# Ternary weights in pieces of 2048, LayerNorm root by Ln, Exp and one Newton step, high parts first for the first keys, and a new order of work

### What is the reference?

```python
# x (16, 224, 512), ctx_768 (16, 750, 384)
x = x + xattn(layernorm(x), ctx_768, Wq, Wk, Wv, Wo, bo)   # 4 heads of 128, softmax over 750 keys
x = x + ffn(layernorm(x), w_gate, w_up, w_down)

def _layernorm(x, axis=-1, eps=1e-05):
    m = jnp.mean(x, axis=axis, keepdims=True)
    v = jnp.var(x, axis=axis, keepdims=True)
    return (x - m) / jnp.sqrt(v + eps)

def act_quant(x):                       # per row
    scale = 127.0 / jnp.clip(jnp.max(jnp.abs(x), axis=-1, keepdims=True), EPS, None)
    return jnp.clip(jnp.round(x * scale), -128.0, 127.0) / scale
def weight_quant(w):                    # ternary, one scale for the whole matrix
    scale = 1.0 / jnp.clip(jnp.mean(jnp.abs(w)), EPS, None)
    return jnp.clip(jnp.round(w * scale), -1.0, 1.0) / scale
def bitlinear(x, w):
    return act_quant(x) @ weight_quant(w).T

def ffn(x, w_gate, w_up, w_down):       # w_gate, w_up (2048, 512), w_down (512, 2048)
    g = bitlinear(x, w_gate)
    u = bitlinear(x, w_up)
    h = jnp.square(jax.nn.relu(g)) * u
    return bitlinear(h, w_down)
```

### What does the change do?

- PIECE goes from 1024 to 2048, so each matrix has 4 pieces; gate and up are laid out by half of their columns. Sums, roundings and cuts are instructions of twice the length.
- The guess of the LayerNorm root is made by ScalarE, exp(-0.5 ln(var + eps)), with the table of both functions loaded at the start; one Newton step on VectorE follows.
- For the first keys, all high by high products of a 128-row slice come first, then the low parts, each awaited on its own. The load of the second slice of keys is split in two as the first was; the V weight comes in three loads. The first unit of V is ordered likewise.
- The warm-up has 11 products in place of 8, and its operand is set by VectorE in place of GpSimd.
- SEQ and PLAN are ordered anew.

```diff
 ROUND = 1536.0
 
-GUESS = 1597463007.0
-NEWTON = 3
+NEWTON = 1
 
 TILES = B * QT
...
 BY_DMA = tuple(range(TILES - 1))
 
-WARM_UP = 8
+WARM_UP = 11
+
+HALVED = (0, 1)
 
 
 MATS = 3
-PIECE = 1024
...
@@ -76,17 +77,17 @@
 
 SEQ = [
     ("K", 0, 0), ("K", 0, 1), ("K", 0, 2), ("K", 0, 3), ("V", 0, 0), ("V", 0, 1), ("XT", 0, 0), ("XT", 0, 1),
-    ("V", 0, 2), ("Q", 0, 0), ("S", 0, 0, 0), ("S", 0, 0, 1), ("S", 0, 1, 0), ("Q", 0, 1), ("T", 0, 0, 0),
-    ("T", 0, 0, 1), ("S", 0, 1, 1), ("S", 0, 2, 0), ("PV", 0, 0), ("S", 0, 2, 1), ("WS", 0), ("K", 1, 0), ("K", 1, 1),
-    ("T", 0, 1, 0), ("T", 0, 1, 1), ("K", 1, 2), ("PV", 0, 1), ("XT", 1, 0), ("XT", 1, 1), ("S", 0, 3, 0),
-    ("S", 0, 3, 1), ("Q", 1, 0), ("Q", 1, 1), ("T", 0, 2, 0), ("T", 0, 2, 1), ("S", 1, 0, 0), ("S", 1, 0, 1),
-    ("PV", 0, 2), ("T", 0, 3, 0), ("T", 0, 3, 1), ("S", 1, 1, 0), ("S", 1, 1, 1), ("PV", 0, 3), ("T", 1, 0, 0),
-    ("V", 1, 0), ("S", 1, 2, 0), ("WS", 1), ("V", 1, 1), ("K", 1, 3), ("T", 1, 0, 1), ("O", 0, 0), ("V", 1, 2),
-    ("O", 0, 1), ("S", 1, 2, 1), ("PV", 1, 0), ("T", 1, 1, 0), ("T", 1, 1, 1), ("S", 1, 3, 0), ("S", 1, 3, 1),
-    ("PV", 1, 1), ("T", 1, 2, 0), ("T", 1, 2, 1), ("PV", 1, 2), ("WS", 2), ("T", 1, 3, 0), ("T", 1, 3, 1), ("XQ", 0),
-    ("PV", 1, 3), ("XQ", 1), ("G", 0, 0), ("O", 1, 0), ("O", 1, 1), ("G", 1, 0), ("G", 1, 1), ("G", 0, 1),
-    ("G", 0, 2), ("G", 1, 2), ("G", 1, 3), ("XQ", 2), ("G", 0, 3), ("G", 2, 0), ("G", 2, 1), ("XQ", 3), ("G", 2, 2),
-    ("G", 2, 3), ("G", 3, 0), ("G", 3, 1), ("G", 3, 2), ("G", 3, 3), ("D", 0), ("D", 1), ("D", 2), ("HT", 3, 0),
+    ("V", 0, 2), ("Q", 0, 0), ("S", 0, 0, 0), ("S", 0, 0, 1), ("S", 0, 1, 0), ("S", 0, 1, 1), ("Q", 0, 1),
+    ("T", 0, 0, 0), ("T", 0, 0, 1), ("S", 0, 2, 0), ("S", 0, 2, 1), ("PV", 0, 0), ("T", 0, 1, 0), ("T", 0, 1, 1),
+    ("K", 1, 0), ("K", 1, 1), ("WS", 0), ("PV", 0, 1), ("XT", 1, 0), ("XT", 1, 1), ("S", 0, 3, 0), ("S", 0, 3, 1),
+    ("Q", 1, 0), ("Q", 1, 1), ("T", 0, 2, 0), ("T", 0, 2, 1), ("S", 1, 0, 0), ("S", 1, 0, 1), ("PV", 0, 2),
+    ("T", 0, 3, 0), ("K", 1, 3), ("T", 0, 3, 1), ("K", 1, 2), ("PV", 0, 3), ("S", 1, 1, 0), ("S", 1, 1, 1), ("WS", 1),
+    ("V", 1, 0), ("T", 1, 0, 0), ("V", 1, 1), ("S", 1, 2, 0), ("T", 1, 0, 1), ("O", 0, 0), ("S", 1, 2, 1),
+    ("V", 1, 2), ("O", 0, 1), ("PV", 1, 0), ("T", 1, 1, 0), ("T", 1, 1, 1), ("S", 1, 3, 0), ("S", 1, 3, 1),
+    ("PV", 1, 1), ("T", 1, 2, 0), ("T", 1, 2, 1), ("WS", 2), ("PV", 1, 2), ("T", 1, 3, 0), ("XQ", 0), ("T", 1, 3, 1),
+    ("G", 0, 0), ("PV", 1, 3), ("G", 0, 1), ("O", 1, 0), ("O", 1, 1), ("XQ", 1), ("G", 0, 2), ("G", 0, 3),
+    ("G", 1, 0), ("G", 1, 1), ("XQ", 2), ("G", 1, 2), ("G", 1, 3), ("XQ", 3), ("G", 2, 0), ("G", 2, 1), ("G", 2, 2),
+    ("G", 2, 3), ("G", 3, 0), ("G", 3, 1), ("G", 3, 2), ("G", 3, 3), ("D", 0), ("D", 1), ("HT", 3, 0), ("D", 2),
     ("HT", 3, 1), ("D", 3)]
 AT = {u: j for j, u in enumerate(SEQ)}
 SPLITS = [u for u in SEQ if u[0] in SPLIT]
@@ -132,113 +133,92 @@
 
 PLAN = {
     "scalar": {
-        ("K", 0, 0): [("high", "V", 0), ("high", "V", 1)],
-        ("K", 0, 1): [("high", "V", 2)],
-        ("K", 0, 2): [("high", "Q", 0), ("high", "Q", 1)],
-        ("K", 0, 3): [("high", "Q", 2)],
-        ("V", 0, 0): [("high", "O", 0), ("high", "Q", 3)],
...
-        ("G", 2, 0): [("cut", DOWN, 7)],
-        ("G", 2, 3): [("quantise", 0, 0)],
-        ("G", 3, 0): [("quantise", 1, 0)],
-        ("G", 3, 1): [("quantise", 1, 2), ("quantise", 1, 3), ("quantise", 1, 1)],
-        ("G", 3, 2): [("cut", DOWN, 3)],
-        ("G", 3, 3): [("quantise", 2, 2)],
-        ("D", 3): [("quantise", 3, 1), ("quantise", 3, 0), ("convert", 3, 1)]},
...
+        ("PV", 1, 2): [("normalise", 1, 3, 0), ("normalise", 1, 3, 1)],
+        ("G", 0, 0): [("round", DOWN, 2)],
+        ("G", 0, 1): [("cut", UP, 2)],
+        ("XQ", 1): [("cut", DOWN, 3), ("cut", UP, 3), ("cut", DOWN, 2)],
+        ("G", 0, 2): [("guess", LN2[1])],
+        ("G", 2, 0): [("quantise", 0, 1)],
+        ("G", 2, 1): [("quantise", 0, 2)],
+        ("G", 2, 2): [("quantise", 0, 3)],
+        ("G", 2, 3): [("quantise", 1, 3)],
+        ("G", 3, 0): [("quantise", 1, 0), ("quantise", 1, 2), ("quantise", 1, 1)],
+        ("G", 3, 3): [("quantise", 2, 3)],
+        ("D", 3): [("convert", 1), ("quantise", 3, 0), ("quantise", 3, 3), ("quantise", 3, 2), ("convert", 3, 0)]},
     "vector": {
-        ("K", 0, 1): [
-            ("low", "V", 0), ("low", "V", 1), ("stats", LN1[0], 0), ("low", "V", 2), ("stats", LN1[0], 1),
...
-        ("G", 3, 0): [("peak", 2, 0, 2), ("peak", 2, 2, 2)],
-        ("G", 3, 1): [
-            ("convert", 0), ("scale", 2), ("quantise", 2, 1), ("quantise", 2, 0), ("quantise", 2, 3), ("convert", 1)],
-        ("D", 0): [("peak", 3, 2, 1), ("peak", 3, 0, 2), ("convert", 2), ("peak", 3, 3, 1), ("scale", 3)],
-        ("D", 1): [("quantise", 3, 3)],
-        ("D", 2): [("quantise", 3, 2), ("convert", 3, 0)]}}
...
+        ("PV", 1, 1): [("newton", LN2[0]), ("inverse", 1, 3, 0), ("centre", 0, 1), ("inverse", 1, 3, 1)],
+        ("WS", 2): [("rows", 0)],
+        ("T", 1, 3, 1): [("round", DOWN, 3)],
+        ("G", 0, 0): [("round", DOWN, 0)],
+        ("PV", 1, 3): [("round", DOWN, 1)],
+        ("G", 0, 1): [("cut", DOWN, 0), ("cut", GATE, 2), ("cut", DOWN, 1)],
+        ("O", 1, 1): [("stats", LN2[1], 0), ("centre", 1, 0)],
+        ("G", 0, 2): [("stats", LN2[1], 1), ("centre", 1, 1), ("newton", LN2[1]), ("rows", 1)],
+        ("G", 1, 1): [("peak", 0, 2, 2)],
+        ("G", 1, 2): [("peak", 0, 0, 2), ("scale", 0)],
+        ("G", 2, 0): [("peak", 1, 0, 2), ("quantise", 0, 0), ("peak", 1, 2, 2), ("scale", 1)],
+        ("G", 2, 3): [("peak", 2, 0, 2)],
+        ("G", 3, 0): [("convert", 0), ("peak", 2, 2, 2)],
+        ("G", 3, 1): [("scale", 2), ("quantise", 2, 0), ("quantise", 2, 2)],
+        ("G", 3, 2): [("quantise", 2, 1), ("peak", 3, 0, 2)],
+        ("D", 0): [("peak", 3, 2, 1), ("peak", 3, 3, 1), ("scale", 3), ("quantise", 3, 1), ("convert", 2)],
+        ("D", 3): [("convert", 3, 1)]}}
...
+        t_int.append(arrived[:, :, :].bitcast(int16).rearrange("p t (c n) -> p t c n", n=2 * D)[:, :, :, 0:D])
+        t_cut.append(arrived[:, :, :].bitcast(bf16).rearrange("p t (c n) -> p t c n", n=2 * D)[:, :, :, 0:D])
+
+        def side(m, k, c):
+
+            half, at = c // (CHUNKS // 2), k % 2 * PIECE // 2 + c % (CHUNKS // 2) * D
+            return t_cut[m][:, 2 * half + k // 2, at:at + D]
...
-                    sp.dma_start(kv_raw[:, 0, 0:CA], kvT[0, 0:128, 0:CA]).then_inc(kv_first_in, 16)
-                    sp.dma_start(kv_raw[:, 0, CA:LK], kvT[0, 0:128, CA:LK]).then_inc(kv_in[0], 16)
+                if k in HALVED:
+
+                    rows = slice(k * 128, (k + 1) * 128)
+                    sp.dma_start(kv_raw[:, k, 0:CA], kvT[0, rows, 0:CA]).then_inc(kv_first_in[k], 16)
+                    sp.dma_start(kv_raw[:, k, CA:LK], kvT[0, rows, CA:LK]).then_inc(kv_in[k], 16)
                 else:
                     load_kv(0, k)
-            load_weight("V")
+            for k in range(KC):
+                sp.dma_start(w_raw["V"][:, k, :], weights_d["V"][k * 128:(k + 1) * 128, :]).then_inc(wv_in[k], 16)
             sp.dma_start(xln[:], rows_of(x, 0)).then_inc(xln_in, 16)
             sp.dma_start(ident[:], ident_d).then_inc(const_in, 16)
             for n in "QO":
...
         def _(act):
+            nc.scalar.preload_act_table_set("natural_log_exp_and_others")
...
                     .then_inc(quantised_by["scalar"], 1)
+
+            def guess(n):
+
+                if n == 0:
+                    act.wait_ge(eps_set, 1)
+                act.wait_ge(meanvar_done, QT * n + QT)
+                nc.scalar.activation(logvar[:, n, :], meanvar[:, n, :, 1], ACT.Ln, bias=eps[:]).then_inc(log_done, 1)
+                act.wait_ge(log_done, n + 1)
+                nc.scalar.activation(rstd[:, n, :], logvar[:, n, :], ACT.Exp, scale=-0.5).then_inc(guess_done, 1)
...
@@ -713,11 +688,11 @@
             for k in range(KC):
                 act.wait_ge(wk_in[k], 16)
                 nc.scalar.activation(w_hi["K"][:, k, :], w_raw["K"][:, k, :], ACT.Copy).then_inc(wk_hi_done, 1)
-                if k == 0:
-                    act.wait_ge(kv_first_in, 16)
-                    nc.scalar.activation(kv_hi[:, 0, 0:CA], kv_raw[:, 0, 0:CA], ACT.Copy).then_inc(kv_first_hi_done, 1)
-                    act.wait_ge(kv_in[0], 16)
-                    nc.scalar.activation(kv_hi[:, 0, CA:LK], kv_raw[:, 0, CA:LK], ACT.Copy).then_inc(kv_hi_done, 1)
+                if k in HALVED:
+                    act.wait_ge(kv_first_in[k], 16)
+                    nc.scalar.activation(kv_hi[:, k, 0:CA], kv_raw[:, k, 0:CA], ACT.Copy).then_inc(kv_first_hi_done, 1)
+                    act.wait_ge(kv_in[k], 16)
+                    nc.scalar.activation(kv_hi[:, k, CA:LK], kv_raw[:, k, CA:LK], ACT.Copy).then_inc(kv_hi_done, 1)
                 else:
                     round_kv(0, k)
...
-            def guess(n):
-
```

(169 more changed lines are left out.)

121 lines of the change are left out of this document (22 added, 99 removed), and 5 rows, old and new, of the table PLAN.

### What does the profiler show before the change?

How to read it: one execution, slowest core, us unless ns; L and a number is a source line. 1 busy time by engine, 2 the same in 40 slices (tenths; PEclk the granted TensorE clock), 3 DMA queues, 4 the chain that set the end, 5 groups by cost and what they waited for, 6 DMA issues and landing times.

```text
span 175.8 us, 2756 instructions; the slowest of 8 cores (174.0 to 175.8 us)
## 1 busy us (share of the span) xinstructions
PE 167.1 (95%) x1002; PEld 133.2 (76%) x1002; DVE 142.0 (81%) x315; ACT 137.7 (78%) x223; POOL 0.9 (1%) x7
## 2 busy tenths in 40 slices
PE   7699999989999999999999999988999999989993
PEld 2488878879988999999888779978766556556572
DVE  0460799869999999789499978999898899999941
ACT  3442968889897999797979988997999998994320
POOL 2000000000000000000000000000000000000000
PEclk9999999999999999999999999999999999999999
DMA  5899999994001277960005999000000000186052
GB/s 117 231 297 295 335 356 324 300 246 154 0 0 23 96 242 177 270 209 4 0 0 150 280 296 323 17 2 4 0 0 0 4 0 0 26 167 122 0 152 61
DMA packets 13853, 23.19 MB, mean 132 GB/s; under 512 B 6384, under 2 KB 6864, under 8 KB 13840
## 3 DMA queue, kind: packets, MB, share of 16 engines
q1 hardware_dynamic: 13840, 23.02, 45.2%
HBM read 20.72 MB, written 0.92 MB: 123 GB/s over the span
## 4 chain that ended last, share of the span: by engine, by line
PE 82%; ACT 7%; DVE 5%; DMA 2%; issue 2%; SPq 0%; DVEq 0%
PE slot L1044 28%; PE slot L1182 11%; PE slot L1107 8%; PE slot L1152 4%; PE slot L1141 3%; PE slot L1160 3%; PE slot L1147 3%; PE slot L1142 3%; DMA kv_raw<-in_kvT 2%; PE slot L1161 2%; PE slot L1164 2%; PE slot L1174 2%; PE slot L1169 2%; PE slot L1170 2%; PE slot L1130 2%
## 5 line engine op out<-in xcount | busy, mean ns | idle before, releaser
L686 ACT ACTIVATE unused<-arrived 128x1024 int8<-128x1024 f32 x24 | 25.3, 1053 | 0.7 <-DMA arrived<-in_wffn 0.2
L1182 PE MATMUL slot<-gate_cut,xqT 128*112 128x512 bf16 x64 | 24.3, 380 | 0.0
L1182 PE MATMUL slot<-up_cut,xqT 128*112 128x512 bf16 x64 | 24.3, 379 | 0.0
L754 ACT ACTIVATE probs<-slot,negmax 112x750 f32<-112x750 f32 x16 | 14.1, 884 | 3.9 <-DVE negmax L1001 3.7
L1044 PE MATMUL slot<-kv_hi,wK_lo 128*128 128x512 f32 (+1 forms) x48 | 16.6, 348 | 0.0
L1044 PE MATMUL slot<-kv_lo,wK_hi 128*128 128x512 f32 (+1 forms) x48 | 16.3, 343 | 0.0
L1014 DVE TENSOR_TENSOR turned_lo<-slot,turned_hi 125x672 fp32r<-125x672 f32 (+1 forms) x20 | 15.7, 805 | 0.6 <-ACT turned_hi L759 0.6
L1107 PE MATMUL slot<-arrived,hqT 128*112 128x512 bf16 (+2 forms) x80 | 14.2, 337 | 0.9 <-ACT arrived L743 0.5
L1001 DVE TENSOR_REDUCE negmax<-slot 112x1 f32<-112x750 f32 x16 | 14.7, 928 | 0.3
L1044 PE MATMUL slot<-wV_hi,kv_lo 128*125 128x512 f32 x36 | 14.6, 405 | 0.0
L1044 PE MATMUL slot<-wV_lo,kv_hi 128*125 128x512 f32 x36 | 14.2, 394 | 0.0
(11 more groups left out here) (131 smaller groups left out, 422.3 us busy)
## 6 DMA issues: line engine op xcount, KB each, us to landing
arrived<-in_wffn SPq DMA_DIRECT2D x24, 512.0 KB, 8.0
kv_raw<-in_kvT SPq DMA_DIRECT2D x5, 375.0 KB, 7.8
wQ_raw<-in_wqT SPq DMA_DIRECT2D x1, 1024.0 KB, 13.1
wO_raw<-in_woT SPq DMA_DIRECT2D x1, 1024.0 KB, 16.3
xln<-in_x SPq DMA_DIRECT2D x2, 448.0 KB, 10.9
x<-in_x SPq DMA_DIRECT2D x2, 448.0 KB, 14.3
wK_raw<-in_wkT SPq DMA_DIRECT2D x3, 256.0 KB, 5.4
wV_raw<-in_wvT SPq DMA_DIRECT2D x1, 768.0 KB, 10.9
```

What stands on the lines that cost most here:

```text
L686: nc.scalar.activation(unused[:], arrived[:, p, :], ACT.Abs, accum_out=sums[:, m, p:p + 1])\
L754: nc.scalar.activation(probs[:, u[2] % 2, u[3], :], psum[slot][0:QR, WIDE], ACT.Exp, bias=negmax[:, i:i + 1], accum_out=rowsum[:, i:i + 1] ...
L1182: last = nc.tensor.matmul(u[0:QR, n * BANK:n * BANK + D], xqT[:, b, k, :], side[:, k, a[0] * D:(a[0] + 1) * D], start=k == 0, stop=k == KD ...
```

### How fast was the old version?

| | |
|---|---|
| time, 3 runs | 178.25 us median (177.39 to 180.52) |
| profiled execution | 177.55 us, of which the span shown is 175.8 us |
| PE, TensorE matmul | 167.1 us busy (95%), 1002 instructions |
| DVE, VectorE | 142.0 us (81%), 315 instructions |
| ACT, ScalarE | 137.7 us (78%), 223 instructions |
| HBM read | 20.72 MB |

### Faster or slower?

Change in run time: +10.5%.

The kernel after took 196.37 us, median of 4 runs (196.29 to 196.42). The kernel before took 179.38 us in the same comparison (177.39 to 198.54, 4 runs); the ratio, after to before, is 1.105, 95% interval 1.098 to 1.112, taken against 177.39 and 178.25 us of the kernel before. It is slower. In a second comparison, six executions, it took 196.59 us, ratio 1.106 (1.104 to 1.109).

What follows compares the result with a forecast made beforehand. The prediction took TensorE, busy 95% of the span, to bound the kernel. Savings of 0.9 us at the start, 1.2 in the middle and 0.4 at the end took 178.25 to 175.75, forecast as 175.8 us, between 173.4 and 178.6.

Steps and rivals of the forecast that it cites:

- TensorE bounds the kernel: Whole span: TensorE is busy 95% of it, so savings on ScalarE and VectorE pay only where TensorE stands still or runs slow.
- the sum: Whole kernel: savings of 0.9 + 1.2 + 0.4 = 2.5 us, taken from 178.25 us.
- Start: First eight key products, 2.88 us: new order and halved second-slice load bring them near later pace, saving 0.9 us, at most 1.3.
- Middle: Four stretches with 2.6 us of TensorE idle time: longer pieces and fewer root steps shorten off-path queues, saving 1.2 us.
- End: Last tile's 0.64 us wait for converting transposed halves: earlier first transpose and conversion on two engines save 0.4 us.
- Middle and end together: Idle stretches in mid-kernel plus the last tile's conversion: savings of 1.2 and 0.4 us.
- All together: Whole kernel: 2.5 us less, 175.75 us; 173.7 us if all of the possible 4.5 us came.
- The way to the other side: Gate, up or down products wait for longer pieces; three waits of about 2 us give about 182 us; slower by over 2%: 0.07.

### Why was the prediction wrong?

**The outcome.** The kernel after is slower by 10.5% because its start makes the granted TensorE clock fall from 1.00 to 0.81, on 45 of 48 pairs of cores over twelve executions. Where a trace shows it, the fall comes at 10 to 11.5 us and the clock is back at 172 to 176 us. Before, 12 of 72 pairs fell. In one execution of the kernel after, cores at the full clock ended after 172.3 us and cores at 0.84 on average after 194.6 us: 22 us. One fallen pair is enough for the whole program, so the kernel before was slow in 8 of 18 executions, at 198.2 to 203.6 us, and the kernel after in all twelve, at 196.3 to 196.7 us.

**What brings it about.** Two edits together: eleven warm-up products in place of eight, which run into the first key product and leave TensorE at 2.4 GHz, and the order of the first keys that hardly ever waits for a low part. The kernel before with that start (the second key slice loaded in halves with it) and nothing else took 198.5 us, with 20 of 20 pairs fallen; the kernel after with eight warm-up products and the old order (the old start) took 175.98 us in the median, with 3 of 24. Either edit undone alone in the kernel after took as many pairs away: 3 of 16 fell with eight warm-up products, 5 of 24 with the old order. With eight warm-up products six of eight cores ran their first keys at half pace; with the old order all ran at 2.4 GHz, but stood still for 4.6 us, summed over eight cores, from 6 to 12 us. The two kernels that fall have neither: all eight cores at 2.4 GHz from about 7 us, 0.1 to 0.4 us still, 306 to 310 products from 6 to 12 us, against 227 to 265 in the five kernels that mostly keep the clock. That this density of work on all cores at once is what the chip answers is a reading that fits all seven kernels, and it is not shown by itself: a kernel with the new order, the full pace and a pause put in was not tried, so whether the order as such has a share stays open. Nor does the count on one core decide its own pair: in the profiled execution of the kernel after, the pair that kept the clock started 37 and 32 products, the others 34 to 37.

The Trainium skill, page "TensorE: Matmul & The Clock Gate", section "Seeing it yourself", tells of a peak-current limiter that takes a die to 13/16 of the clock, 1.95 GHz, once three of its cores run dense matmuls. The level agrees: the rows say 0.81, and 512 columns in 0.263 us are 1.95 GHz. The unit does not: here pairs of cores fell, often a single pair of the die (cores 6 and 7 at 0.84, cores 4 and 5 at 1.00), and the measurement decides. Nor did dense products on all cores always bring it: in its profile the kernel before has all eight cores at 2.4 GHz without a pause from 12 to 30 us, and it kept 60 of 72 pairs at 1.00.

**Step by step.**

- *TensorE bounds the kernel, the number and shapes of its products stay but for three more warm-up products, so its time stays and the change can only take away idle time or time below its pace.* TensorE does bound it. This is the step that failed: the clock at which it runs was taken from a row of nines as given, and the three extra warm-up products stood in the sum at nothing. With three more products TensorE was busy for 188.9 us in place of 167.1. The term that is missing is +22 us.
- *Start, 0.9 us, at most 1.3: the new order and the second slice's load in halves bring the first eight key products from 2.88 us near the later pace.* They took 1.71 us after on core 1, 1.2 us less, but not by that mechanism. The kernel before already issued the eight high by high products of the first slice ahead of the low ones, and what held them was the pace of 1.2 GHz. The kernel after with eight warm-up products and the new order had 2.88 to 2.89 us again on six of eight cores; the kernel before with eleven and the old order had 1.60 to 2.21 us. So the warm-up products, which the sum does not name, took the time away, and that the size was near is luck. What the new order ends are waits behind these eight, such as the 1.1 us for the low part of the second slice on core 1 of that same kernel. Cores that kept their clock ended after 172.2 us in the mean with the new start and 173.2 us with the old one, so the start is worth 1.0 us there. It is the step that did the harm.
- *Middle, 1.2 us of 2.6 us that TensorE stands still from 20 to 40 and from 100 to 160 us.* With the old start kept, idle time in these stretches went from 2.6 to 1.8 us, 0.8 us: a wait of 0.5 us for a cut piece of the down weight is gone, and one of two waits for a transposed high part. The sums of absolute values went from 24 x 1053 ns to 12 x 1910 ns, 25.3 to 22.9 us, so a doubled piece saves about 0.2 us; VectorE went from 142.0 to 137.4 us and ScalarE from 137.7 to 133.7 us. As forecast, most of that was off the path.
- *End, 0.4 us from the conversion of the last tile.* The wait, 0.64 us of the chain and 0.4 us of TensorE's own idle time, is gone: the last transposes are followed at once by the last 24 products, at the full clock too.
- *Middle and end together, 1.6 us.* The kernel after with the old start is 1.05% faster than before (0.8 to 1.3%), 1.9 us.
- *All together, 2.5 us less.* Cores at the full clock ended after 175.1 us in the mean before and 172.2 us after (six cores in three executions), 2.9 us less. So the forecast was near for the work of a core whose clock stays, in part by luck, and only for that.
- *The way to the other side: rounding and cutting of longer pieces comes too late, 182 us.* It did not happen. On cores at the full clock TensorE waits up to 1.0 us for a transposed high part and nowhere for a cut piece. The time ended on that side by another way.

The forecast was a ratio near 0.986, with 0.07 on slower. The kernel before gave a hint that was not to be had from its page alone: a fourth run, in the comparison, took 198.54 us, and 4 of its 7 executions in a later comparison took 198.2 to 203.6 us.

### What carries over to other kernels?

When a multi-core kernel's TensorE is already over 90% busy, look at the spans and granted clocks of all cores ahead of any stage, over several executions, and count how many cores fall: one pair at 0.81 costs 22 us here, seven times the 3 us that the whole change brings on a core at the full clock. Closing the last pauses of the first microseconds on all cores at once can cost more than it brings; the same later work with a start that keeps the half pace or a few short waits took 175.3 to 176.2 us where no pair fell. Such a start makes the fall rarer and does not end it: of 16 executions of these three kernels 8 still had a fallen pair and took 196.0 to 201.6 us. So a change of this kind is judged by how often the clock falls, beside the time when it does not. A change that is faster on the cores that keep their clock and slower in the median is two changes, and they are told apart by putting the start back alone.

### What did the runs show of the hardware?

- The clock falls by pairs of cores, not by die. Where any fell, it was one to four pairs in an execution, and both cores of a pair always together, in every execution whose clocks are on record.
- The fall comes at 10 to 11.5 us in each fallen core that was traced (22 cores of three executions), and the clock is back at 172 to 176 us, in the kernel after and in the kernel before with the new start alike, in the middle of gate and up products that go on without a pause.
- The clock does not always come back then. In three executions without a trace (the kernel before, and the kernel after with the old start) one pair had a mean clock of 0.814 to 0.822 over about 200 us, which leaves hardly any of it at 1.00, and the program took 201.6 to 203.6 us. In each of them at least one more pair had fallen too.
- At 0.81 fp32r products of 512 columns take 1.13 times as long (0.233 to 0.262 us) and bf16 products 1.22 times (0.216 to 0.263 us): at the full clock the fp32r stream takes 512 columns in 0.233 us, 2.2 columns per ns and not 2.4, so it has less to lose (a reading of the two paces, not tried by itself). The kernel as a whole lost 194.6 / 172.3 = 1.13.
- The row of the granted clock reads 1.00 in the first microseconds while products start at 1.2 GHz (0.44 us for 512 columns). The pace of the products, not that row, shows whether a warm-up worked.
